# Edge counting mixed into the first five weight products of a graph network

### Which function is being tuned?

```python
# x is the normalised and rectified input, (256, 768); q are the query embeddings, 512 rows
xr = einsum('ni,rio->rno', x, W_rel)              # rel0, rel1, rel2
out = x @ W_root + bias                           # root
for r in range(3):
    m = etype == r
    s = segment_sum(where(m[:, None], xr[etype, src], 0), dst, 256)
    c = segment_sum(m, dst, 256)
    out = out + s / maximum(c, 1)[:, None]
h = relu(out)
hg = h @ Wg[:, :768].T
qg = q @ Wg[:, 768:].T + bg                       # qg0, qg1: 256 rows each
attn = sigmoid(hg[:, :, None] + qg[:, None])      # the gate
# last layer: weight of each edge
ew = sigmoid(relu(edge_attr @ edge_W1 + edge_b1) @ edge_W2 + edge_b2)
```

### Which lines change?

The order of the early jobs becomes T.a, rel0, rel1, rel2, qg0, qg1, counts, column sums, turned counts, root. Three edge tiles run ahead of the first product; the other 63 are spread over the 30 half pieces of the five products, two or three behind each. The five products all use the first half of PSUM, the counts and the logits the second: the counts fill three banks of it, the logits share the fourth in pairs. x is loaded and normalised first; the first three weight pieces are loaded, and their high parts written, ahead of the later attributes. Loops over edge tiles are written out. The column sums and the turned counts stand between pieces of root. The diff, cut:

```diff
-JOBS = (["counts", "qg0", "qg1", "T.a"]
-        + ["a.rel0", "countT", "countrow", "a.rel1", "a.rel2", "a.root", "T.a.h", "a.hg", "a.al1", "T.a.qi", "a.al"]
+JOBS = (["T.a", "a.rel0", "a.rel1", "a.rel2", "qg0", "qg1", "counts", "countrow", "countT"]
+        + ["a.root", "T.a.h", "a.hg", "a.al1", "T.a.qi", "a.al"]
...
+EARLY = UNITS[:5]
+def tile_at(h):
+    return GROUP + 2 * h + min(h, 3)
+ROOT_JOB = JOBS.index("a.root")
+SECOND = {"counts", "countrow", "countT"}
+def half(j):
+    if j <= ROOT_JOB:
+        return int(JOBS[j] in SECOND)
+    return (j - ROOT_JOB) % 2
...
+        def z_out(e, w):
+            return ps[:, 4 * half(job("counts")) + 3, (e % 2) * EW:(e % 2) * EW + w]
...
+            sp.dma_start(x[:], d["x"].rearrange("(t p) f -> p t f", p=P)).then_inc(x_here, 16)
+            for n in range(2):
+                attributes(n)
+            for p in range(PIECES):
+                piece(p)
+            for n in groups_from(GROUP * 2, tile_at(2)):
+                attributes(n)
...
             for h in range(2):
-                attributes(h + 1)
-                sp.dma_start(qraw[:, 3 * h:3 * h + 3], q[:, 3 * h:3 * h + 3]).then_inc(q_here, 16)
-            attributes(3)
-            sp.dma_start(x[:], d["x"].rearrange("(t p) f -> p t f", p=P)).then_inc(x_here, 16)
-            weights(0, unit("a.al2") + 1)
+                sp.dma_start(qraw[h], q[:, 3 * h:3 * h + 3]).then_inc(q_here, 16)
+            for p in range(PIECES * len(EARLY)):
+                a, b = next_tiles(p)
+                piece(p + PIECES)
+                for n in groups_from(a + 2 - (2 if p == 0 else 0), b + 2):
+                    attributes(n)
+            weights(unit("a.hg"), unit("a.al2") + 1)
...
+            for n in range(2):
+                attributes(n)
+            norm_std(0)
             columns("a")
+            split_to(0, 2)
+            for n in groups_from(GROUP * 2, tile_at(2)):
+                attributes(n)
...
+            for p in range(PIECES * len(EARLY)):
+                split_to(0, p + PIECES - 1)
+                for n in groups_from(*next_tiles(p)):
+                    attributes(n)
+                if p < KB:
+                    act.activation(qhi[:, p], qraw[p // 3][:, p % 3], ACT.Copy).then_inc(q_hi, 1)
...
+            dve.wait_ge(x_here, 16)
+            normalise("a")
             dve.wait_ge(idx_here, 16)
...
+            def edge_tile(e):
+                count_hot(e)
+                if e >= 2 and e % 2:
+                    edge_logit(e - 3)
+                    edge_logit(e - 2)
...
+            for e in range(GROUP):
+                edge_tile(e)
             columns("a")
+            split_to(0, 0)
+            for p in range(PIECES * len(EARLY)):
+                for e in range(tile_at(2 * p), tile_at(2 * p + 2)):
+                    if e == tile_at(2 * p + 1):
+                        split_to(0, p + PIECES - 1)
+                    edge_tile(e)
+                if p % PIECES == PIECES - 1:
+                    name = EARLY[p // PIECES]
+                    if name[:2] == "qg":
+                        split_parts(name, int(name[2]))
+                    else:
+                        take(name, xr[:, int(name[-1]), 1])
...
             def open_job(name):
                 j = job(name)
-                if j >= 2:
-                    wait_upto(j - 2)
+                before = [i for i in range(j) if half(i) == half(j)]
+                if before:
+                    wait_upto(before[-1])
...
+                        if between:
+                            between(i, kk)
...
+            def edge_tile(e):
+                k = e % GROUP
+                pe.wait_ge(oh_here, e + 1)
+                count_tile(k, e == 0, e == TILES - 1).then_inc(aux_done if e == TILES - 1 else oh_used, 1)
+                if e >= 2:
+                    pe.wait_ge(z_read, e - e % 2)
...
+            pe.wait_ge(cst_here, 16)
+            turn_rows("a")
+            for e in range(GROUP):
+                edge_tile(e)
+            for n, name in enumerate(EARLY):
+                def between(i, kk, n=n):
+                    h = 2 * (PIECES * n + i) + kk
+                    for e in range(tile_at(h), tile_at(h + 1)):
+                        edge_tile(e)
...
+            def between_root(i, kk):
+                if (i, kk) == (0, 1):
+                    sum_counts()
+                elif (i, kk) == (1, 1):
+                    turn_counts()
```

More of the change, by code:

```diff
@@ L51 @@
 NO_EDGE = -1e30
-UNITS = (["qg0", "qg1"]
-         + [f"{l}.{w}" for l in "ab" for w in ("rel0", "rel1", "rel2", "root", "hg", "al1", "al2")]
+UNITS = (["a.rel0", "a.rel1", "a.rel2", "qg0", "qg1"] + [f"a.{w}" for w in ("root", "hg", "al1", "al2")]
+         + [f"b.{w}" for w in ("rel0", "rel1", "rel2", "root", "hg", "al1", "al2")]
          + ["gat1.0", "gat2.0", "rgat1.0", "rgat1.1", "rgat1.2", "rgat2.0", "rgat2.1", "rgat2.2"]
@@ L236, in build @@
         half_bias = r(7168, D)
-        qraw = g(0, KB, B * L)
+        qraw = [v.rearrange("p a b -> p (a b)").rearrange("p (k n) -> p k n", k=KB // 2) for v in (cnt[:], nat[:])]
         cT = g(4608, NT, NREL * N)
@@ L270, in flat @@
         def flat(j, n):
-            s = 4 * (j % 2)
+            s = 4 * half(j)
             return ps[:, s:s + 4, :].rearrange("p b c -> p (b c)")[:, 0:n]
         def rows(j, t, w=HALF):
-            s = 4 * (j % 2) + 2 * t
+            s = 4 * half(j) + 2 * t
             return ps[:, s:s + 2, 0:w]
@@ L417, in build, with count_out, groups_from, next_tiles @@
         heads_before = {n: sum(ATT[m][1] for m in att_names[:i]) for i, n in enumerate(att_names)}
-        Z_BANK = 4 * ((job("counts") + 1) % 2)
+        def z_out(e, w):
+            return ps[:, 4 * half(job("counts")) + 3, (e % 2) * EW:(e % 2) * EW + w]
+        def count_out(a, b):
+            return ps[:, 4 * half(job("counts")):4 * half(job("counts")) + 3, :].rearrange("p b c -> p (b c)")[:, a:b]
+        def groups_from(a, b):
+            return [n for n in range(TILES // GROUP) if a <= GROUP * n < b]
+        def next_tiles(p):
+            return tile_at(2 * p + 2), tile_at(2 * p + 4)
         def turn_of(k, a):
@@ L440, in _, with attributes, piece @@
         def _(sp):
[L441 to L445, removed]
+            def attributes(n):
+                if n >= 2:
+                    sp.wait_ge(ea_split, n - 1)
+                sp.dma_start(ea[0:EK, n % 2, :], d["edge_attr_T"][:, n * GROUP * P:(n + 1) * GROUP * P]).then_inc(ea_here[n % 2], 16)
+            def piece(p):
+                w = d["weights"].rearrange("(u k p) f -> u p k f", k=2, p=P)
+                if p >= PIECES:
+                    sp.wait_ge(w_lo, p - PIECES + 1)
+                sp.dma_start(raw[:, p % PIECES], w[p]).then_inc(raw_here[p % PIECES], 16)
             def weights(a, b):
                 w = d["weights"].rearrange("(u i k p) f -> (u i) p k f", i=PIECES, k=2, p=P)
-                def load(u):
+                with sp.Fori(a, b) as u:
                     for i in range(PIECES):
[L453 to L466, removed]
+                        sp.wait_ge(w_lo, u * PIECES + (i + 1 - PIECES))
+                        sp.dma_start(raw[:, i], w[bass.ds(u * PIECES + i, 1)].rearrange("o p k f -> (o p) k f")).then_inc(raw_here[i], 16)
             def gate_loads(l):
@@ L536, in _, with split_attributes, split_queries @@
             pool.wait_ge(ones_set, 1)
[L538 to L555, removed]
+            low = slice(EA, 2 * EA)
+            def split_attributes(n):
+                pool.wait_ge(ea_hi, n + 1)
+                pool.tensor_tensor(eap[low, n % 2], ea[low, n % 2], eap[low, n % 2], ALU.subtract).then_inc(ea_split, 1)
+            def split_queries(k, done):
                 pool.wait_ge(q_hi, k + 1)
-                pool.wait_ge(ea_split, 2 * k + 2 * (STEPS - KB + 1))
-                block = slice(k, k + 1) if isinstance(k, int) else bass.ds(k, 1)
-                pool.tensor_tensor(qlo[:, block], qraw[:, block], qhi[:, block], ALU.subtract).then_inc(q_lo, 1)
+                pool.wait_ge(ea_split, done)
+                pool.tensor_tensor(qlo[:, k], qraw[k // 3][:, k % 3], qhi[:, k], ALU.subtract).then_inc(q_lo, 1)
                 pool.wait_ge(q_lo, k + 1)
[L564 to L568, removed]
             def store_low_parts(at, dram):
@@ L571, in store_low_parts @@
                 pool.dma_start(by_tile(dram), glo.bitcast(F32)).then_inc(lo_stored, 16)
-            for i in range(2):
-                store_low_parts(i, d["qg_parts"][1][i * N:(i + 1) * N])
+            for n in range(2):
+                split_attributes(n)
+            for n in groups_from(GROUP * 2, tile_at(2)):
+                split_attributes(n)
+            pool.wait_ge(set_up, 4)
+            pool.wait_ge(ea_split, len(groups_from(0, tile_at(2))))
+            pool.tensor_tensor(bias[64:P], braw[64:P], half_bias[64:P], ALU.subtract).then_inc(bias_here, 1)
+            pool.wait_ge(bias_here, 1)
```

(214 more changed lines are left out.)

48 lines of the change are left out of this document (18 added, 30 removed).

### What did one profiled run look like?

One profiled execution on the slowest core, in us unless ns is written; L12 is line 12 of the kernel. 1 busy time (PEld: TensorE's weight loads), 2 busy tenths in 40 slices (PEclk: granted clock), 3 DMA queues, 4 the chain that ended last, 5 costly groups with the idle time before them and its releaser, 6 DMA issues.

```text
span 1331.9 us, 18527 instructions
## 1 busy us (share of the span) xinstructions
PE 1217.2 (91%) x6234; PEld 1062.8 (80%) x6234; DVE 873.6 (66%) x1320; ACT 613.0 (46%) x705; POOL 415.8 (31%) x396
## 2 busy tenths in 40 slices
PE   6789998999999989999988997999899899999896
PEld 3468977667699777676877987997899899999885
DVE  7995625999754269997734535432775688888555
ACT  2244324777633257775332334322333465565431
POOL 3420001889700029895000000000000367777200
PEclk9999998999999989999998978989999899999998
DMA  6327527333055273330421510330455755555240
GB/s 197 116 87 260 165 73 235 96 95 95 0 168 188 78 207 95 95 95 29 153 75 41 166 48 1 110 116 1 133 189 159 246 155 150 160 152 156 65 143 24
DMA packets 51917, 160.36 MB, mean 120 GB/s; under 512 B 6114, under 2 KB 8880, under 8 KB 51728
## 3 DMA queue, kind: packets, MB, share of 16 engines
q1 hardware_dynamic: 41392, 116.57, 29.4%
q0 software_dynamic: 7968, 36.97, 9.3%
q10 hardware_dynamic: 2496, 5.97, 1.2%
HBM read 150.05 MB, written 7.86 MB: 119 GB/s over the span
## 4 chain that ended last, share of the span: by engine, by line
PE 75%; DVE 9%; ACT 4%; DMA 4%; issue 3%; POOL 2%; SPq 1%; ACTq 0%; POOLq 0%; DVEq 0%
PE ps L1396 32%; PE ps L1557 11%; PE ps L1545 6%; PE ps L1701 6%; PE ps L1689 5%; PE ps L1655 4%; PE ps L1456 3%; PE ps L1609 2%; PE ps L1529 2%; DMA G<-hA_rows,src_col 2%; DMA G<-in_L_gnn_query_embs 1%; PE ps L1446 1%; PE ps L1596 1%; DVE G L1094 1%; PE ps L1631 1%
## 5 line engine op out<-in xcount | busy, mean ns | idle before, releaser
L942 DVE TENSOR_TENSOR wlo<-raw,whi 128x1536 fp32r<-128x1536 f32 x108 | 189.4, 1758 | 168.4 <-ACT whi L672 167.7
L672 ACT ACTIVATE whi<-raw 128x1536 fp32r<-128x1536 f32 x108 | 160.4, 1487 | 215.3 <-PE ps L1396 199.6
L1094 DVE TENSOR_TENSOR G<-ps,G 128x768 f32<-128x768 f32 x256 | 241.5, 957 | 22.9 <-ACT ps L788 10.8
L585 POOL TENSOR_TENSOR raw<-G 128x768 f32<-128x768 f32 x128 | 233.2, 1823 | 61.4 <-DVE G L1094 32.5
L788 ACT ACTIVATE ps<-ps 128x768 f32<-128x768 f32 x256 | 203.2, 795 | 61.6 <-PE ps L1545 61.3
L1545 PE MATMUL ps<-R 128*128 128x384 f32 x512 | 205.0, 484 | 12.0 <-DVE G L1094 6.5
L1557 PE MATMUL ps<-raw,cst 128*128 128x384 f32 x512 | 208.0, 490 | 2.7 <-ACT raw L782 1.4
L1396 PE MATMUL ps<-whi,thi 128*128 128x384 f32 x672 | 173.9, 340 | 17.0 <-DVE tlo L956 9.4
L1396 PE MATMUL ps<-whi,tlo 128*128 128x384 f32 x672 | 172.6, 338 | 0.0
L1396 PE MATMUL ps<-wlo,thi 128*128 128x384 f32 x672 | 172.5, 337 | 0.0
L1545 PEld LDWEIGHTS ps<-R 128*128 128x128 f32 x512 | 98.5, 196 | 82.9 <-issue 12.5
(11 more groups left out here) (166 smaller groups left out, 1524.6 us busy)
## 6 DMA issues: line engine op xcount, KB each, us to landing
raw<-in_weights SPq DMA_DIRECT2D x108, 768.0 KB, 4.4
G<-in_L_gnn_query_embs SPq DMA_DIRECT2D x64, 192.0 KB, 4.9
R<-qg_parts SPq DMA_DIRECT2D x32, 192.0 KB, 3.7
R<-hg_parts SPq DMA_DIRECT2D x24, 192.0 KB, 3.0
G<-in_edges POOLq DMA_DIRECT2D x22, 192.0 KB, 3.6
G<-in_edge_attr_T SPq DMA_DIRECT2D x22, 147.0 KB
G<-in_query_T SPq DMA_DIRECT2D x2, 768.0 KB, 5.1
qg_parts<-R ACTq DMA_DIRECT2D x2, 768.0 KB, 7.0
```

The costliest lines, as they stand in the source:

```text
L585: pool.tensor_tensor(psumm[:, s], prod[:, k % 4, 0], prod[:, k % 4, 1], ALU.add).then_inc(sum_done[s], 1)
L672: act.activation(whi[:, p % PIECES], raw[:, p % PIECES], ACT.Copy).then_inc(w_hi, 1)
L942: dve.tensor_tensor(wlo[:, p % PIECES], raw[:, p % PIECES], whi[:, p % PIECES], ALU.subtract).then_inc(w_lo, 1)
L1094: dve.tensor_tensor(two(prod[:, k % 4, a]), slot(k, a), two(qrep[:, s, a]), ALU.mult).then_inc(mul_done[turn_of(k, a)[0]], 1)
```

### What were the times without the change?

| what | before |
|---|---|
| time, median of 3 runs | 1326.11 us |
| profiled execution, its time | 1333.62 us |
| profiled execution, span | 1331.9 us |
| PE busy | 1217.2 us (91%) |
| DVE busy | 873.6 us (66%) |
| ACT busy | 613.0 us (46%) |
| POOL busy | 415.8 us (31%) |
| granted TensorE clock, mean | 0.962 |
| chain that ended last: PE, DVE | 75%, 9% |

### What was predicted before the run?

It took VectorE, not TensorE, to bound the kernel where the change acts, with TensorE setting the pace afterwards. The terms -14.9 - 4.5 + 5 + 6 gave about -8 us, so 1317 us, range 1304 to 1330.

### Faster or slower?

Change in run time: +0.54%.

The changed kernel takes 1333.26 us (median of 20 runs, 1325.91 to 1340.58); the kernel before, on the same chips, 1326.69 us (20 runs). The ratio is 1.0054 with a 95% interval of 1.0034 to 1.0073: slower by half a per cent, 16 us above the forecast and outside its range. The profiled execution of the changed kernel has a span of 1336.8 us.

What follows compares the result with a forecast made beforehand.

Steps and rivals of the forecast that it cites:

- At most the 14.9 us: Counting with one-hot tiles, 12 to 85 us: TensorE's waiting for VectorE can go, at most 14.9 us.
- The gap of some 4.5 us: Between the last query product and the first relation product: some 4.5 us, mostly the query product's evictions, can go.
- A later start: Start of the stage: x and a weight piece come first, first product near 20 us, about 5 us lost.
- the hand-off: Five products share one PSUM half, each waits for the last eviction: 1 to 2 us each, about 6 us.
- The strongest way to the other side: One-hot buffers and logit bank tie both engines: 0.7 us waits in each of 30 half pieces, time near 1338 us.

### Why was the prediction wrong?

The forecast was 1317 us, some 8 us below the kernel before; measured were 1333.26 us against 1326.69.

- "At most the 14.9 us" of TensorE's waiting in counting would go: these waits went from 14.7 to 2.9 us, and VectorE did not become the limit; it was busy 70.67 of the 105.76 us from the end of the first product on. As a bound the 14.9 us were too low: the 66 tiles take TensorE about 52 us when nothing holds it, and before they lay over 78 us.
- The gap of some 4.5 us between the last query product and the first relation product would go: it did, and 3.3 us of waiting with it; the turning of the input that lay in it moved to the start.
- A later start costs about 5 us: near enough. It is 16.9 us of waits against 9.8 in the first traces, 7.1 more, and 14.9 against 10.4 in the second, 4.5 more. The first product started at 22.5 and 22.4 us, where 20 was forecast; TensorE's first counting tile ran at 7.3 us before, not at 11.3, which is its first logits.
- The step that failed is the hand-off, where a job opens in the half of PSUM that the product before it has just filled: "two edge tiles cover 1.8 us of it, which leaves 1 to 2 us each, about 6 us in all". The hand-offs cost 11.7 us of waits in place of the 6, and the tiles covered nothing on ScalarE. Where a product ends, the change has ScalarE split the attributes of the next tiles first, and that split waits for the logits of the last tile behind the product; the eviction stands behind it. The order within ScalarE's program was in the diff and was not followed up. Behind the query products, VectorE's two subtractions also wait for both of ScalarE's copies: 4.3 us behind qg0.
- Not in the sum at all: half speed behind waits. In the changed kernel 13.7 us of the stage ran at 1.2 GHz in both traces, against 3.4 and 10.2 in those of the kernel before, so at most some 2 to 5 us, an estimate by half of the difference.
- The strongest way to the other side, both engines tied in every half piece, was not what happened: waits for one-hots and logits inside the stage are small, and they stay small without the hand-offs.

The main cause of the outcome, a kernel no faster than the one before, is that order: the mixing removed the waits that it aimed at, and ScalarE's late evictions, with the two-step eviction of the query products and the half speed behind both, ate that gain. With the eviction alone put ahead of the attribute split the kernel took 1321.86 us, 11.4 less than the changed one; with the query products alone copied out plainly 1325.64 us, 7.6 less (some 5 less by the ratios to the kernel before); with both 1317.01 us, 16.3 less, which is faster than before (ratio 0.9937, 0.9911 to 0.9964). With both, TensorE's waits at the five hand-offs went from 11.7 us to none, and the stage ended at 165.0 us, against 177.4 and 176.8: some 12 of the 16.3 us. The Trainium skill, "TensorE: Matmul & The Clock Gate", section "Architectural detail: the array is 16× 32×32, not 1× 128×128", says that the queues of ScalarE and VectorE are strictly first in, first out. The trace agrees: an eviction of ScalarE, whose product had ended, started 0.95 us after the attribute split in front of it (52.92 and 53.87 us), and that split had kept ScalarE idle for 3.94 us. With the five evictions reading SBUF and waiting for no product, but in the same order, four of those waits stayed, at 1.9, 1.9, 1.4 and 4.3 us, and the kernel took 1330.29 us.

That the kernel is not merely level but 6.6 us slower is explained in part. Two traces each put the end of the stage, the start of the relation sums, at 175.4 and 178.0 us before, 177.4 and 176.8 after; some 3 us more lie in the gate behind it, where the first loads of query rows land 10.2 to 10.6 us after issue in place of 7.6, and some 2 us in the gate of the second layer (171.4 and 172.1 us against 170.4 and 169.2). Why is open, and the stage's own share is known no better than the 2.6 us by which its end differs between two traces of one kernel.

### What carries over to other kernels?

When work is interleaved, read each engine's own order at every hand-off: an eviction must stand ahead of anything that waits for work issued behind the product, or the filler delays what it was to hide. In this kernel it paid that outputs without a second buffer leave PSUM by one plain copy on each of two engines, with splits and stores made later from SBUF. Waits alone may not measure what mixing can win, as part of what an engine loses can stand in its busy time: compare with what the same work takes where nothing holds it. An experiment that takes away one wait shows nothing if the engine is held by another in front of it; the timeline at one hand-off tells that before a run does.

### What did the hardware show unexpectedly?

VectorE's narrower one-hot comparison (128x256) took 0.97 us where GpSimd's subtraction of the attributes ran and 0.28 us elsewhere, as in the timeline of the kernel before:

```profile
61.53 0.99 POOL L543 TENSOR_TENSOR R<-G,R 32x384 fp32r<-32x384 f32 x1 [0.50 <-ACT R L714]
61.65 0.97 DVE L1004 TENSOR_SCALAR G<-codes,idf 128x256 bf16<-128x256 bf16 x1
...
63.13 0.28 DVE L1004 TENSOR_SCALAR G<-codes,idf 128x256 bf16<-128x256 bf16 x1
```

Spread over the stage, the mixing made this comparison cheaper by itself: mean 349 ns in the changed kernel against 556 ns, some 14 us less of VectorE over 66 tiles. The Trainium skill, "SBUF — State Buffer", section "Terms", describes a port pair that VectorE and GpSimd share and that one of them holds for a whole instruction; a comparison that ends 0.1 us after the subtraction agrees with it.

In one trace of the changed kernel a wait of TensorE of 1.9 us, at the first hand-off, was followed by a stretch at half speed; in the second trace the same wait was not, the half-speed stretches lay elsewhere, and their sum was the same 13.7 us.

The clock column reads 1.00 for the first microseconds of both kernels, yet the matmuls there are slow: the first four counting matmuls of the kernel before took 1.46 us at 7.29 us, four of the same at 17.27 us 0.82 us. The 13.7, 10.2 and 3.4 us do not count this start.
